# The second stage written out: a top-k search that holds the last batch's output part and the next batch's activations

## What was changed

The loops of the second stage are written out, on all engines, and the order is set by hand in pairs of rounds (p = 0 to 12).

- Tile 1 is counted by DVE in even rounds and by ACT in odd rounds. DVE counts tiles 0, 1, 0 in a pair, ACT tiles 2, 3, 2, 3, 1. The result that nobody reads is 1 byte an entry instead of 2.
- `b_z` has two buffers. While batch i is searched, DVE, ACT and PE also do the output part of batch i-1 (masks 1 to 3, copies, products, sums and the addition to X) and the normalisation, first product and row maxima of batch i+1. The tuples `B_XN` to `B_TOP` say in which pair each tile's step comes. On DVE the extra steps of a pair stand after its third count; on ACT after its first two counts; on POOL after the even round.
- Normalising (`b_xn_scalar`) goes from DVE to ACT, as an Identity with scale and bias, and ACT makes the residual again for the output part (`b_rest_scalar`), since `xn` is now two tiles for the transposes, one for the row under work (`b_y`) and one for `b_out`.
- The transposed rows share one half of `xT_hi` and `xT_lo` for the activations (two tiles) and the other for the output part (two groups of 128 x 4), in PSUM banks 3 and 0, 1.
- The tail of a row (L1183 to L1186) has three operations instead of four.
- The first batch's activations stand ahead of its search, and the last batch's output part after its search, with nothing beside them. There the maximum of a tile stands between two tiles of the first product.
- `b_out` is loaded after the first stage, behind `b_syn`; `b_abs_junk` moves to the first stage's memory, and the semaphore `b_sign` of the first stage is counted on `b_low`.

```diff
+B_XN, B_LOW, B_MADE, B_Z, B_TOP = (2, 4, 7, 8), (4, 6, 8, 9), (4, 7, 8, 9), (6, 8, 9, 10), (7, 10, 11, 11)
+def b_bank(n):
+    return 4 if n >= TILES - TB and n % 2 else 2
...
-        b_z = m("b_z", [P, TB, HID])
+        b_z = m("b_z", [P, 2, TB, HID])
+        b_junk = m("b_junk", [P, TB, HID], mybir.dt.int8)
...
+        b_y, b_out = xn[:, 2, :], xn[:, 3, :]
...
+    def b_round_pool(i, r):
+        now, then = (odd, even) if r % 2 else (even, odd)
+        for g in (2, 0, 3, 1):
+            q = slice(g, g + 1)
+            pool.wait_ge(sem(f"search_cnt{g}"), ROUNDS * i + r + 1)
+            if g == 1 and r % 2:
+                k(pool.tensor_scalar(take[:, q], cnt[:, q], float(HID - 2 * SYN_K), now[:, q], ALU.is_le, ALU.mult))
+            else:
+                enough = float(SYN_K if g < 2 else 2 * SYN_K - HID)
+                k(pool.tensor_scalar(take[:, q], cnt[:, q], enough, now[:, q], ALU.is_ge, ALU.mult))
+            k(pool.tensor_tensor(low[:, q], low[:, q], take[:, q], ALU.add))
+            pool.tensor_tensor(cand[:, q], low[:, q], then[:, q], ALU.add).then_inc(sem(f"search_try{g}"), 1)
+        if r + 1 < ROUNDS:
+            k(pool.tensor_scalar(now, now, 0.25, None, ALU.mult))
+    b_ln_pool(0)
+    for i in range(B):
+        b_begin_pool(i)
+        for r in range(ROUNDS):
+            b_round_pool(i, r)
+            p = r // 2
+            if r % 2 == 0:
+                if p == 1 and i + 1 < B:
+                    b_ln_pool(i + 1)
+                if i and p in (3, 5, 7, 9):
+                    b_row_pool((i - 1) * TB + (p - 3) // 2)
+    for j in range(TB):
+        b_row_pool((B - 1) * TB + j)
...
+    def b_xn_scalar(i, t):
+        act.wait_ge(sem("b_ln"), i + 1)
+        act.activation(xn[:, t % 2, :], X[:, i * TB + t, :], ACT.Identity, bias=b_ln[:, i % 3, 1, t:t + 1],
+                       scale=b_ln[:, i % 3, 0, t:t + 1]).then_inc(sem("ln_xn"), 1)
+    def b_turned_scalar(i, t):
+        act.wait_ge(sem("ln_xT_ps"), TB * xT_turn("b", i) + t + 1)
+        act.activation(xT_hi[:, :, t % 2 * P:(t % 2 + 1) * P], ps[:, 3, :].rearrange("p (c t) -> p c t", c=C), ACT.Copy)\
+            .then_inc(sem("ln_xT_hi"), 1)
+    def b_hidden_scalar(i, j, q):
+        n = (i * TB + j) * 4 + q
+        act.wait_ge(sem("b_hT_ps"), n + 1)
+        if n >= 2:
+            act.wait_ge(sem("b_hT_used"), n - 1)
+        act.activation(xT_hi[:, :, (2 + q % 2) * P:(3 + q % 2) * P], ps[:, q % 2, :].rearrange("p (c t) -> p c t", c=4), ACT.Copy)\
+            .then_inc(sem("b_hT_hi"), 1)
+    def b_rest_scalar(i, j):
+        n = i * TB + j
+        if n:
+            act.wait_ge(sem("b_tail"), n)
+        act.activation(b_y, X[:, n, :], ACT.Identity, bias=b_ln[:, i % 3, 1, j:j + 1], scale=b_ln[:, i % 3, 0, j:j + 1])\
+            .then_inc(sem("b_rest"), 1)
+    def b_count_scalar(i, r, g):
+        act.wait_ge(sem(f"search_try{g}"), search_tries(i, r))
+        act.activation(b_junk[:, g, :], b_z[:, i % 2, g, :], ACT.Sign, bias=cand[:, g:g + 1], scale=-1.0 if g == 1 else 1.0,
+                       accum_out=cnt[:, g:g + 1]).then_inc(sem(f"search_cnt{g}"), 1)
+    b_xn_scalar(0, 0)
+    b_xn_scalar(0, 1)
+    for t in range(TB):
+        b_turned_scalar(0, t)
+        if t + 2 < TB:
+            b_xn_scalar(0, t + 2)
+    for i in range(B):
+        for p in range(ROUNDS // 2):
+            b_count_scalar(i, 2 * p, 2)
+            b_count_scalar(i, 2 * p, 3)
+            if i and p < 2 * TB:
+                for q in range(2):
+                    b_hidden_scalar(i - 1, p // 2, p % 2 * 2 + q)
+            if i and p in (2, 4, 6, 8):
+                b_rest_scalar(i - 1, (p - 2) // 2)
+            if i + 1 < B:
+                for t in range(TB):
+                    if p == B_XN[t]:
+                        b_xn_scalar(i + 1, t)
+                    if p == B_LOW[t]:
+                        b_turned_scalar(i + 1, t)
+            b_count_scalar(i, 2 * p + 1, 2)
+            b_count_scalar(i, 2 * p + 1, 3)
+            b_count_scalar(i, 2 * p + 1, 1)
+    for j in range(TB):
+        for q in range(4):
+            b_hidden_scalar(B - 1, j, q)
+        b_rest_scalar(B - 1, j)
...
+    def b_count_vector(i, r, g):
+        dve.wait_ge(sem(f"search_try{g}"), search_tries(i, r))
+        dve.tensor_scalar(b_junk[:, g, :], b_z[:, i % 2, g, :], cand[:, g:g + 1], 0.0, ALU.is_ge, ALU.add, accum_out=cnt[:, g:g + 1])\
+            .then_inc(sem(f"search_cnt{g}"), 1)
+    def b_end_vector(i):
+        for g in range(4):
+            dve.wait_ge(sem(f"search_try{g}"), search_tries(i, ROUNDS))
+        k.later(dve.tensor_scalar(b_edge[:, 2:4], low[:, 2:4], -1.0, None, ALU.mult))
+        k(dve.tensor_copy(b_edge[:, 0:2], low[:, 0:2]))
+    def b_mask_vector(i, j):
+        z = b_z[:, i % 2, j, :]
+        dve.scalar_tensor_tensor(z, z, b_edge[:, j:j + 1], z, ALU.is_ge, ALU.mult).then_inc(sem("b_h"), 1)
...
+    def b_sum_vector(i, j):
+        n = i * TB + j
+        dve.wait_ge(sem("b_hT_used"), (n + 1) * 4)
+        dve.wait_ge(sem("b_rest"), n + 1)
+        dve.scalar_tensor_tensor(b_y, ps[:, b_bank(n), :], b_st[:, 3:4], b_y, ALU.mult, ALU.add).then_inc(sem("b_y_used"), 1)
+        dve.wait_ge(sem("b_y_used"), n + 1)
+        k(dve.tensor_tensor(b_y, b_y, b_out, ALU.add))
+        k(dve.bn_stats(b_st[:, 9:15], b_y))
+        k(dve.bn_aggr(b_st[:, 4:6], b_st[:, 9:15]))
+        dve.tensor_scalar(b_st[:, 7:8], b_st[:, 5:6], LN_EPS, None, ALU.add).then_inc(sem("row_var"), 1)
+    def b_tail_vector(i, j):
+        n = i * TB + j
+        k(dve.scalar_tensor_tensor(b_y, b_y, b_st[:, 4:5], b_rows[:, 0, :], ALU.subtract, ALU.mult))
+        dve.wait_ge(sem("row_rstd"), TILES + n + 1)
+        k(dve.scalar_tensor_tensor(b_y, b_y, b_st[:, 8:9], b_rows[:, 1, :], ALU.mult, ALU.add))
+        dve.tensor_tensor(X[:, n, :], X[:, n, :], b_y, ALU.add).then_inc(sem("b_tail"), 1)
+    b_stats_vector(0)
+    dve.wait_ge(sem("b_rows_in"), 32)
+    k(dve.tensor_scalar(b_rows[:, :, :], b_rows[:, :, :], tg[:, 4:5], None, ALU.mult))
+    dve.sem_inc(sem("weights"), 1)
+    b_means_vector(0)
+    dve.wait_ge(sem("b_bsyn_in"), 32)
+    for t in range(TB):
+        b_turned_vector(0, t)
+        if t:
+            b_z_vector(0, t - 1)
+            b_top_vector(0, t - 1)
+    b_z_vector(0, TB - 1)
+    b_top_vector(0, TB - 1)
+    b_begin_vector(0)
+    for i in range(B):
+        for p in range(ROUNDS // 2):
+            b_count_vector(i, 2 * p, 0)
+            b_count_vector(i, 2 * p, 1)
+            b_count_vector(i, 2 * p + 1, 0)
+            if i:
+                if p in (2, 4, 6, 8):
+                    b_sum_vector(i - 1, (p - 2) // 2)
+                if p < 2 * TB:
+                    for q in range(2):
+                        b_hidden_vector(i - 1, p // 2, p % 2 * 2 + q)
+                if p in (1, 3, 5):
+                    b_mask_vector(i - 1, (p + 1) // 2)
+                if p in (3, 5, 7, 9):
+                    b_tail_vector(i - 1, (p - 3) // 2)
+            if i + 1 < B:
+                if p == 0:
+                    b_stats_vector(i + 1)
+                if p == 1:
+                    b_means_vector(i + 1)
+                for t in range(TB):
+                    if p == B_LOW[t]:
+                        b_turned_vector(i + 1, t)
+                for t in range(TB):
+                    if p == B_Z[t]:
+                        b_z_vector(i + 1, t)
+                    if p == B_TOP[t]:
+                        b_top_vector(i + 1, t)
+        b_end_vector(i)
+        if i + 1 < B:
+            b_begin_vector(i + 1)
+        b_mask_vector(i, 0)
+    for j in range(TB):
+        for q in range(4):
+            b_hidden_vector(B - 1, j, q)
+        if j + 1 < TB:
+            b_mask_vector(B - 1, j + 1)
+        if j:
+            b_sum_vector(B - 1, j - 1)
+            b_tail_vector(B - 1, j - 1)
+    b_sum_vector(B - 1, TB - 1)
+    b_tail_vector(B - 1, TB - 1)
+    dve.wait_ge(sem("b_tail"), TILES)
...
+    def b_hidden_tensor(i, j, q):
+        n = (i * TB + j) * 4 + q
+        pe.wait_ge(sem("b_h"), i * TB + j + 1)
+        if n >= 2:
+            pe.wait_ge(sem("b_hT"), n - 1)
+        for c in range(4):
+            u = pe.transpose(ps[:, q % 2, c * P:(c + 1) * P], b_z[:, i % 2, j, (4 * q + c) * P:(4 * q + c + 1) * P], ident[:, :])
+        u.then_inc(sem("b_hT_ps"), 1)
+    def b_out_tensor(i, j, q):
+        n = i * TB + j
+        x = slice((2 + q % 2) * P, (3 + q % 2) * P)
+        pe.wait_ge(sem("b_hT"), n * 4 + q + 1)
+        if q == 0 and n:
+            pe.wait_ge(sem("b_y_used"), n - (i == B - 1 and j > 0))
+        for c in range(4):
+            for part in (xT_hi, xT_lo):
+                u = pe.matmul(ps[:, b_bank(n), :], part[:, c, x], b_tout[:, 4 * q + c, :], start=(q == 0 and c == 0 and part is xT_hi),
+                              stop=(q == 3 and c == 3 and part is xT_lo))
+        u.then_inc(sem("b_hT_used"), 1)
+    b_turn_tensor(0, 0)
+    for t in range(TB):
+        if t + 1 < TB:
```

(71 more changed lines are left out.)

155 lines of the change are left out of this document (55 added, 100 removed).

## What the kernel has to compute

```python
def _L0_ffn_ref(x, W_syn, b_syn, W_out, b_out, gamma, beta):
    z = x_flat @ ternary_quant(W_syn).T + b_syn
    k = max(1, int(N * (1.0 - TARGET_SPARSITY)))
    topv, _ = jax.lax.top_k(z, k)
    thresh = topv[:, -1:]
    hidden = jnp.where(z >= thresh, jax.nn.relu(z), 0.0)
    out = hidden @ ternary_quant(W_out).T + b_out
    return layernorm(x + out, gamma, beta)
...
x = x + jnp.tanh(g_ffn[0]) * _L0_ffn_ref(_layernorm(x, axis=-1), ...)
```

## Where the time went without the edit

| | us |
|---|---|
| median of three runs | 3627.24 (3622.87 to 3627.38) |
| the profiled execution | 3632.95 |
| its span | 3631.2 |
| busy in the span: PE, DVE, ACT, POOL | 2379.0, 2470.6, 1680.2, 823.8 |

### One profiled run, no edit

The page is one execution under the profiler, slowest core; times in us unless marked ns, Lnnn a source line. Parts: engine busy times, 40 slices in busy tenths (PEclk is TensorE's granted clock), DMA queues, the critical chain, the costliest instruction groups (busy, mean ns, idle before and its releaser), DMA issues.

```text
span 3631.2 us, 41752 instructions
## 1 busy us (share of the span) xinstructions
PE 2379.0 (66%) x12378; PEld 1982.2 (55%) x12378; DVE 2470.6 (68%) x4232; ACT 1680.2 (46%) x3289; POOL 823.8 (23%) x2434
## 2 busy tenths in 40 slices
PE   3322505226051066699999999456999928999998
PEld 2212404114041055577878788445887827888887
DVE  7888697886979953276767777555777756454443
ACT  3466292561929801255555555114666614333332
POOL 1044161340614500022222222012223320000000
PEclk7665857658575586699999999657999969999999
DMA  4000000000000003644444443003222225332232
GB/s 166 12 0 0 0 0 0 0 0 0 0 13 0 0 18 127 237 138 129 137 129 137 122 146 98 8 12 85 58 56 59 53 76 180 104 111 96 99 111 73
DMA packets 93950, 253.40 MB, mean 70 GB/s; under 512 B 17692, under 2 KB 18972, under 8 KB 86628
## 3 DMA queue, kind: packets, MB, share of 16 engines
q1 hardware_dynamic: 91236, 243.00, 21.5%
q0 software_dynamic: 2560, 8.42, 0.6%
HBM read 162.20 MB, written 22.05 MB: 51 GB/s over the span
## 4 chain that ended last, share of the span: by engine, by line
PE 45%; DVE 11%; issue 9%; ACT 4%; DMA 2%; POOL 1%; SPq 1%; POOLq 0%; ACTq 0%; DVEq 0%; PEldq 0%
PE ps L87 12%; PE ps L89 11%; PE ps L88 11%; PE ps L1905 3%; DVE c_junks L1252 2%; PE ps L2041 1%; ACT c_junks L166 1%; DVE g_pT_lo L1521 1%; PE ps L1895 1%; PE ps L1896 1%; PE ps L1931 1%; PE ps L1934 1%; DVE e_k_lo L1309 1%; DVE e_cT_lo L1387 1%; ACT g_p L927 1%
## 5 line engine op out<-in xcount | busy, mean ns | idle before, releaser
L166 ACT ACTIVATE b_junk_high<-b_z,b_tk 128x2048 bf16<-128x2048 f32 x208 | 414.7, 1994 | 210.3 <-POOLq L172 149.9
L158 DVE TENSOR_SCALAR_CACHE_REDUCE b_junk_low<-b_z,b_tk 128x2048 bf16<-128x2048 f32 x208 | 471.8, 2342 | 1.7 <-POOLq L175 1.7
L1784 PE MATMUL ps<-ident,b_z 128*128 128x128 f32 x256 | 43.3, 341 | 560.1 <-DVEq L1159 533.5
L1784 PEld LDWEIGHTS ps<-ident,b_z 128*128 128x128 f32 x256 | 40.1, 182 | 564.1 <-DVEq L1159 535.2
L604 POOL TENSOR_SCALAR e_p<-e_p,e_st 128x512 f32<-128x512 f32 x256 | 173.6, 698 | 662.4 <-DVE e_st L1329 662.4
L826 ACT ACTIVATE e_p<-ps,e_st 128x512 f32<-128x512 f32 x256 | 173.8, 686 | 144.4 <-DVE e_st L1318 144.4
L1324 DVE TENSOR_TENSOR e_pT_lo<-ps,e_pT_hi 128x512 fp32r<-128x512 f32 x256 | 174.0, 680 | 46.2 <-ACT e_pT_hi L832 42.3
L638 POOL TENSOR_SCALAR g_p<-g_p,g_st 128x128 f32<-128x128 f32 (+3 forms) x256 | 132.2, 537 | 311.7 <-DVE g_st L1502 311.7
L185 POOL TENSOR_SCALAR b_tk<-b_tk 128x1 f32<-128x1 f32 x416 | 122.0, 293 | 299.0 <-DVEq L197 192.4
L927 ACT ACTIVATE g_p<-ps,g_st 128x128 f32<-128x128 f32 (+3 forms) x256 | 131.6, 526 | 80.7 <-DVE g_st L1497 80.7
L1613 DVE TENSOR_TENSOR h_h<-ps,h_sg 128x512 f32<-128x512 f32 (+1 forms) x80 | 50.9, 637 | 173.5 <-ACT h_sg L976 173.3
(11 more groups left out here) (465 smaller groups left out, 8244.0 us busy)
## 6 DMA issues: line engine op xcount, KB each, us to landing
h_w<-in_l_blob SPq DMA_DIRECT2D x80, 512.0 KB, 3.6
e_g<-e_g_kept SPq DMA_DIRECT2D x32, 1024.0 KB, 6.1
e_qkw<-e_qkw_kept SPq DMA_DIRECT2D x32, 640.0 KB, 4.2
h_w<-in_l_blob SPq DMA_DIRECT2D x80, 256.0 KB
e_xs<-e_q_hi SPq DMA_DIRECT2D x128, 128.0 KB, 2.3
e_g_kept<-e_g SPq DMA_DIRECT2D x8, 1024.0 KB, 6.0
e_xs<-e_k_hi SPq DMA_DIRECT2D x64, 128.0 KB, 2.3
e_k<-e_k_hi SPq DMA_DIRECT2D x64, 128.0 KB, 2.3
```

What stands on the lines that cost most here:

```text
L158: dve.tensor_scalar(junk[j], data[:, j, :], cand[:, j:j + 1], 0.0, ALU.is_ge, ALU.add, accum_out=cnt[:, j:j + 1])\
L166: act.activation(junk[j], data[:, j, :], ACT.Sign, bias=cand[:, j:j + 1], accum_out=cnt[:, j:j + 1])\
```

## Forecast, written ahead of the run

A batch was taken as a sum of phases, only the search bound by an engine, DVE's counts. 140 + 2 x 169 + 148 + 66.4 = 692.4 against 865.1, starting 1.6 earlier, gains 174: 3453 us (3418 to 3515).

## Timing with the edit

Faster: a run takes 4.6% less time than it did.

| | before, us | after, us |
|---|---|---|
| median | 3627.31 (4 runs, 3622.87 to 3638.58) | 3461.68 (4 runs, 3456.12 to 3464.36) |
| profiled execution | 3632.95 | 3463.31 |
| its span | 3631.2 | 3461.6 |

The ratio is 0.9537, with a 95% interval of 0.9512 to 0.9562: 165.6 us faster. The forecast was 3453 (3418 to 3515): the time lies 8.7 above it and inside the range.

What follows compares the result with a forecast made beforehand.

Steps and rivals of the forecast that it cites:

- Part 1: Search with tile 1 shared: a pair costs ACT's five counts, 10.0 us; the bare search becomes 130 us instead of 118.
- Parts 2 and 3: Middle-batch search: the larger of DVE's and ACT's work per pair adds up to 160.4 us; PE's queue adds 6.5.
- Part 2: Work put into a middle search: DVE 153.7 us, ACT 146.8; a lead or lag of some 2 us is free.
- Part 4: Joints between searches: 2.3 us each; a middle batch 169, batch 0 140, batch 3 148.
- Part 5: Stage's ends: ACT's first count moves to about 205.4; the uncovered last output part takes 16 us a tile, 64 in all.
- At nothing: Items priced at 0: the counts' 8-bit junk write, a change of table, unrolling, moved rows and the b_out load.
- The rule that speaks against it: PE matmul bursts with waits between fall back to the low clock; taken to its end in the searches, 3515 us.
- (a): PE's clock never rises in a search, every matmul at 0.43: 62 us more, 3515; chance 0.10.
- (b): The engines' queues run ahead and the stalls vanish: 33 us less, 3420; chance 0.13.
- (c): In the searches ACT waits for POOL as before, 56 us in all: 3509; chance 0.12.
- (d): No overlap in the second stage, an in-order wait makes the parts follow each other: 3636 us; chance 0.02.
- (e): The 8-bit write stretches every count in the search; at 1.0 us a count 3713 us; chance 0.03.

Runs made afterwards that it cites:

- The reordered run: Changed kernel with only the last batch's output part reordered: four banks, DVE's steps singly between copies, ACT's residual behind the next tile's first copy; 3434.01 us.
- the joined kernel: Changed kernel with PE's transposes moved ahead of z tiles, the last output part reordered and the last maximum moved from pair 11 to 12; 3417.42 us, ratio 0.941.

## Review

### Why the prediction was right, step by step

**Part 1** held: sharing alone makes ACT the full engine, 9.9 a pair (10.0 predicted). It costs 38, and not the 48 that 12 a search would make.

**Parts 2 and 3** gave the right sum from terms that were not all right. For a middle batch the larger of the two engines, with 6.5 for pair 5, against ACT's pairs in batch 1 of the changed kernel:

```
pair        0     1     2     3     4     5     6     7     8     9     10    11    12
predicted  11.3  11.2  12.4  12.9  13.0  19.4  14.5  12.7  13.2  12.8  12.1  11.4  10.0
measured   11.5  12.5  12.3  11.8  12.8  18.8  12.1  12.0  17.8  11.4   9.9  10.2  11.2
```

Pair 5 was read right, to the mechanism: pair 4 begins at 392.40, PE's output matmuls at 403.31 (10.9 behind it; 10.2 predicted), and its transposes at 416.44 (24.0; 24.1 predicted to their end, which is 417.0, 24.6 behind).

```profile
403.31 0.79 PE L1962 MATMUL ps<-b_tout,xT_hi 128*128 128x512 f32 x1 [10.41 <-DVE xT_lo L1268]
...
416.44 1.03 PE L1951 MATMUL ps<-ident,b_z 128*128 128x128 f32 x8
```

ACT stood 7.8, against 7.1. Moving the transposes took the stall away, which shows the cause.

The step that failed is "In pairs 8 and 9 ACT's turned copy waits likewise for a z tile on PE (about 6 and 1 us), but DVE is the later one there". The waits were sized right, 5.8 and 0.9; the one in pair 8 was on the path: 17.8 instead of 13.2. These are the first counts of pairs 8 and 9 on ACT, and on DVE its wait in pair 5 and the same first counts:

```profile
448.04 1.99 ACT L813 ACTIVATE b_junk<-b_z,b_tk 128x2048 int8<-128x2048 f32 x1
...
465.81 1.99 ACT L813 ACTIVATE b_junk<-b_z,b_tk 128x2048 int8<-128x2048 f32 x1
```

```profile
417.70 1.29 DVE L1268 TENSOR_TENSOR xT_lo<-ps,xT_hi 128x512 fp32r<-128x512 f32 x2 [6.23 <-ACT xT_hi L801]
...
450.22 2.33 DVE L1252 TENSOR_SCALAR_CACHE_REDUCE b_junk<-b_z,b_tk 128x2048 int8<-128x2048 f32 x1
...
463.78 2.35 DVE L1252 TENSOR_SCALAR_CACHE_REDUCE b_junk<-b_z,b_tk 128x2048 int8<-128x2048 f32 x1 [0.93 <-POOL b_tk L589]
```

In pair 5 DVE stands 6.2 itself, for ACT's copies. What pairs 6 and 7 cost it beyond ACT's work only takes it from level with ACT to 2.2 behind, which is about the lag that Part 2 itself calls free; and while ACT stands in pair 8 it comes to 2.0 ahead. So ACT waits for no count of DVE until the last pair: of the thirteen pairs it stands 18.4 us, 17.3 of it for PE's transposes and 1.1 for a candidate. Pairs 6, 7 and 9 to 11, priced by DVE, came out 7.9 shorter in all, and pair 8 was 4.6 longer. That the two errors nearly cancel, 164.1 for the thirteen pairs against 166.9, is luck. Adding the larger of two engines pair by pair is wrong in both directions where a lead can be carried from one pair into the next.

**Part 4** held: the joint is 2.4 (2.3), a middle batch 166.6 and 167.1 (169), batch 0 139.4 (140), the last search 146.6 (146.4 without its end).

**Part 5**: the first count is at 204.92 (205.4). The open end is the term that was mis-sized: 72.1 from the last count, where 1.6 + 66.4 = 68 was predicted. The mechanism named there is the right one (the residual needs the tail, the transposes need the mask), but a tile in the middle of it takes 18.2 (857.31 to 875.52), not 16: ACT's residual step stands in the queue before the copies, and behind the pause of 4.26 that this gives PE, ten matmuls come 0.43 apart and not 0.23, 2 us in all. The reordered run shows that neither PE's nor DVE's work set those 72 us, but the order (and the banks that were changed with it).

**At nothing**: the 1-byte result costs nothing, as argued; 1994 ns, against 1994 ns with 2 bytes in the kernel before and 1989 ns in the run with sharing alone. The Identity steps were taken at 0.6 and took 0.81, 0.71 from start to start (441.37 to the count at 442.08): 0.9 more on ACT in a batch.

**The sum**: 691.8 from the first count, 692.4 predicted; the stage ends at 896.76 instead of 1072.05, a gain of 175.3 for 174. What the stage gave was not all kept. Between the two profiles 5.7 went elsewhere: the fourth stage, which the change doesn't touch, is 7.3 longer, and the rest gives 1.6 back. The same stretch, from its first load to the next stage's, before and after:

```profile
1298.00:1405.10 107.10, 63.15 (x256) 50.94 (x256) 57.80 (x106) 11.37 (x17) 4.07 (x4) 0.79 0.04 15
```

```profile
1121.30:1235.70 114.40, 69.66 (x256) 55.66 (x256) 57.84 (x106) 11.47 (x17) 4.06 (x4) 0.72 0.04 14
```

The same 256 matmuls took 6.5 more of PE, at a mean clock of 0.72 instead of 0.79. In seven of the eight experiments this stage took 108.1 to 109.7, at 0.76 to 0.78, and in the joined one 112.8, at 0.73. So it looks like scatter of that stage's clock rather than a price of the change; with one profile of each kernel that isn't shown, and why the clock was lower in these two runs wasn't found. The forecast set a stage's gain against whole executions and left no room for this.

**The rule that speaks against it.** In the searches PE's clock has a mean of 0.64 to 0.76, neither the 0.50 that the rule taken to its end would give nor what the output parts had. In pair 4 of batch 1 the first ten matmuls after a pause of 10.4 start 0.43 apart (the second 0.59 behind the first), and the 38 behind them 0.23. The rule of the Trainium skill ("TensorE: Matmul & The Clock Gate", section "HAM oscillation — how this bites in real kernels") is seen behind the long pauses, in the searches and again in the open end. What it costs in such a burst is some 2 us of PE's time (10 x 0.20, an estimate), of 7.8 that ACT stands in pair 5.

**The rivals.** (a) fell with those clocks. (b), 3420, is not what the change did, but is where it can be brought: the joined kernel takes 3417, with the stall of pair 5 and the long end gone. (c) fell: ACT waits 3.3 us for POOL. (d) was a real danger, mis-priced: without overlap the kernel takes 3685, not 3636, mainly because an output part that runs alone costs 72 in this form and not the 56 of before. (e) fell with the duration of a count.

### What to carry to other kernels

Room that a rebalancing frees is worth nothing by itself, and may cost: the split that loses 38 us alone gains 57 once other stages' work fills the freed engine. Once phases overlap, look at the in-order queue that they share: 1 us of transposes behind a long product held two engines for 7 us, and moving it, with the like ones of two later tiles, gave an eighth of the whole gain again. And the end that nothing covers deserves its own order, with one short step between each two that another engine waits for.
